# A routed second layer regrouped: from 79 visits of 128 slots to 64 rounds of two 64-slot half visits

### What does this kernel compute?

```python
x = x + tanh(g_xattn[0]) * long_convolution(ctx, ctx, layernorm(x))      # x: (8, 128, 256)
x = x + tanh(g_ffn[0]) * moe0(layernorm(x))                              # 8 experts, top 2, hidden 128, shared 512
x = x + tanh(g_xattn[1]) * causal_attention(layernorm(x), ctx, ctx)      # 16 heads
# moe1, on xf = layernorm(x) as 1024 tokens x 256
scores = sigmoid(xf @ w_router)                                          # 32 experts in 8 groups
combine = top 6 experts of the best 4 groups, weighted by their score    # (1024, 32)
eo = einsum("etm,emh->eth", silu(g) * u, down_w)                         # g, u: xf by gate_w, up_w, hidden 176
x = x + tanh(g_ffn[1]) * (einsum("te,eth->th", combine, eo) + shared(xf))
```

### What does the change do?

The slots are regrouped into half visits of 64, each of one expert: (6144 / 64 + 31) / 2, rounded up, makes 64 rounds of two half visits. In a round the first half visit's slots stand in columns 0 to 63 of TensorE's array and the second's in columns 64 to 127, each with its own expert's weights. A round has its own gathered tile, so there are 64 gathers where there were 48, 64 scatters where there were 79, and one table of 6 x 64 columns in place of the two (6 x 48 and 6 x 79). Gate and up weights of all experts are resident, three quarters of them loaded once the router's logits are there; the first half's are read in place, the second half's are copied by ScalarE in each round (128 x 704 words). Down weights are resident too; the second half's come by a DMA for each round into two buffers. The copy out of `x_all` by VectorE is gone. The end sums half of the six rows by products with the identity on TensorE and half on VectorE. Some products whose results nobody reads, in the earlier parts, have other shapes, and thirty such stand after the last round.

```diff
-NTILE = T * K1 // SLOTS
-NV = NTILE + E1 - 1
+PARTS = 2
+SUB = SLOTS // PARTS
+NR = -(-(T * K1 // SUB + E1 - 1) // PARTS)
...
+NXG, NXS, NY, NW = 7, 2, 5, 2
+SPARE = 8
+AHEAD = 2
+SUB_BITS, PART_BITS = SUB.bit_length() - 1, PARTS.bit_length() - 1
+CODE = E1 * SLOTS
...
+            def load_gate_up(n, k):
+                src = a["w1"][SHARED[1] + k * QTILES:SHARED[1] + (k + 1) * QTILES, :, n * P:(n + 1) * P]
+                dst = w_gu[:, n, k * QW:(k + 1) * QW].rearrange("p (t m) -> p t m", m=P)
+                sp.dma_start(dst, src.rearrange("t p m -> p t m")).then_inc(gate_up_in[k], 16)
...
+            def load_down(k):
+                rows = down_rows[SHARED[1] * P + k * QW:SHARED[1] * P + (k + 1) * QW, :]
+                sp.dma_start(w_down[0:MC, k * QE:(k + 1) * QE, :].rearrange("p e (c d) -> p (e c) d", c=KT),
+                             rows.rearrange("(n p) d -> p n d", p=MC)).then_inc(down_in[k], 16)
...
+            sp.wait_ge(L[1]["logits"], 1)
+            for k in range(QUARTERS):
+                for n in range(2):
+                    load_gate_up(n, k)
+            for k in range(QUARTERS - 1):
+                load_gate_up(2, k)
+            sp.wait_ge(L[1]["comb_ready"], 1)
+            sp.dma_start(token_rows[:, D:ROW].rearrange("(b s) e -> s b e", b=B), comb).then_inc(comb_kept, 16)
+
+
+            def second_down(j):
                 k = j % NW
                 if j >= NW:
                     sp.wait_ge(y2_done, j - NW + 1)
-                e = sp.value_load(visit_expert_id[j:j + 1, 0:1], min_val=0, max_val=E1 - 1)
-                sp.dma_start(wd[k][0:MC], down_rows[bass.ds(e * M1 + SHARED[1] * P, M1), :].rearrange("(c p) d -> p c d", c=KT)).then_inc(wt_in[k], 16)
-
-            sp.wait_ge(L[1]["logits"], 1)
-            load_quarter(0)
-            sp.wait_ge(L[1]["comb_ready"], 1)
-            sp.dma_start(token_rows[:, D:ROW].rearrange("(b s) e -> s b e", b=B), comb).then_inc(comb_kept, 16)
-            sp.wait_ge(expert_ready, 3)
-            sp.wait_ge(L[1]["x_full"], 4)
-            sp.wait_ge(L[1]["logits"], 1)
+                e = sp.value_load(visit_expert_id[j:j + 1, 1:2], min_val=0, max_val=E1 - 1)
+                sp.dma_start(d_second[k][0:MC], down_rows[bass.ds(e * M1 + SHARED[1] * P, M1), :].rearrange("(c p) d -> p c d", c=KT)).then_inc(wt_in[k], 16)
+
+            sp.wait_ge(L[1]["y_bank"], 2 * KT)
+            load_gate_up(3, 0)
+            sp.wait_ge(comb_kept, 16)
+            sp.wait_ge(hotU_ready, GROUPS_B)
+            load_down(0)
+            load_gate_up(2, QUARTERS - 1)
+            load_down(1)
+            sp.wait_ge(expert_ready, 1)
+            sp.wait_ge(L[1]["yT_ready"], B // 2)
             for j in range(NW):
-                visit_weights(j)
-            sp.wait_ge(visits_ready, 1)
-            load_quarter(1)
-            sp.wait_ge(scatter_ready, 1)
+                second_down(j)
             sp.wait_ge(owners_ready, 1)
-            sp.wait_ge(x_new, 12)
-            for k in range(2, QUARTERS):
-                for t in range(QTILES):
-                    load_part(k, t)
-                    if t % 2 == 1:
-                        visit_weights(NW + (k - 2) * (QTILES // 2) + t // 2)
-            for j in range(NW + 2 * (QTILES // 2), NV):
-                visit_weights(j)
+            for k in range(1, QUARTERS):
+                load_gate_up(3, k)
+                if k > 1:
+                    load_down(k)
+            for j in range(NW, NR):
+                second_down(j)
...
-                pool.indirect_dma_start(xg[k], None, token_rows, bass.IndirectOffsetOnAxis(ap=gather_ids[:, NTILE - 1 - j:NTILE - j], axis=0),
+                pool.indirect_dma_start(xg[k], None, token_rows, bass.IndirectOffsetOnAxis(ap=gather_ids[:, j:j + 1], axis=0),
...
+            def round_x(j):
                 act.wait_ge(xs_T, j + 1)
+                if j >= NXS:
+                    act.wait_ge(gu2_done, j - NXS + 1)
+                act.copy(xs[j % NXS], bank[XS_BANK[j % 2]][:, 0:D].rearrange("p (c s) -> p c s", c=KT)).then_inc(xs_out, 1)
+
+            def second_weights(j):
+                e = act.value_load(visit_expert_id[j:j + 1, 1:2], min_val=0, max_val=E1 - 1)
+                act.wait_ge(gate_up_in[last_expert(j) // QE], 16 * NB)
+                if j == 0:
+                    act.wait_ge(scatter_ready, 1)
+                if j >= 2:
+                    act.wait_ge(gu2_done, j - 1)
+                act.copy(w_second[j % 2], w_units[:, bass.ds(e, NB, E1), :]).then_inc(second_ready, 1)
+
...
+            act.wait_ge(expert_ready, 1)
+            round_x(0)
+            second_weights(0)
+            round_x(1)
+            second_weights(1)
+            round_silu(0)
+            for j in range(NR + 1):
+                if j + 2 < NR:
+                    second_weights(j + 2)
+                if j + 1 < NR:
+                    round_silu(j + 1)
+                if j + AHEAD < NR:
+                    round_x(j + AHEAD)
                 if j > 0:
+                    round_y(j - 1)
...
-            def tile_weight(j):
-                k, c = j % NXG, NV - 1 - j
+            def slot_weights(j):
+                k = j % NXG
                 dve.wait_ge(xg_in[k], 16 * (j // NXG + 1))
                 if j >= 2:
                     dve.wait_ge(slot_weighed, j - 1)
-                dve.tensor_tensor_reduce(weighed_slot[j % 2][:], xg[k][:, D:ROW], slot_hot[:, c, :], 1.0, 0.0, ALU.mult, ALU.add,
-                                         slot_weight[:, c:c + 1]).then_inc(slot_weighed, 1)
-
-            def visit_weight(j):
-                c = NV - 1 - j
-                mine = slot_hot[:, c, 0:1]
-                mine = bass.AP(mine.tensor, mine.offset, [mine.ap[0], [E1 + 1, E1]])
-                dve.wait_ge(slot_weighed, min(j + 1, NTILE))
-                if j >= 2:
-                    dve.wait_ge(ys_ready, j - 1)
-                    dve.wait_ge(weight_ready, j - 1)
-                dve.tensor_tensor_reduce(weighed_visit[j % 2][:], slot_weight[:, c:c + E1], mine, 1.0, 0.0, ALU.mult, ALU.add,
-                                         weight[j % 2][:]).then_inc(weight_ready, 1)
-
-            def visit_x(j):
-                i = dve.value_load(visit_tile_id[j:j + 1, 0:1], min_val=0, max_val=NTILE - 1)
-                dve.wait_ge(xs_out, min(j + 1, NTILE))
-                if j >= 2:
-                    dve.wait_ge(gu2_done, j - 1)
-                dve.tensor_copy(xs[j % 2], x_all[:, bass.ds(i, 1), :, :].rearrange("p o c s -> p (o c) s")).then_inc(xs_ready, 1)
+                dve.tensor_tensor_reduce(weighed_slot[j % 2][:], xg[k][:, D:ROW], slot_hot[:, j, :], 1.0, 0.0, ALU.mult, ALU.add,
+                                         weight[:, j:j + 1]).then_inc(slot_weighed, 1)
...
-                dve.tensor_reduce(pair_sum[:, b], pair_in[:, b].rearrange("p k d -> p d k"), AX.X, ALU.add).then_inc(pairs_added, 1)
-                dve.wait_ge(x_new, 12)
+                for k in range(K1 // 2, K1):
+                    dve.wait_ge(x_new, 12 + (K1 // 2) * b + k - K1 // 2)
+                    dve.tensor_tensor(X[:, b], X[:, b], pair_in[:, b, k], ALU.add).then_inc(x_new, 1)
+                dve.wait_ge(x_new, 12 + (K1 // 2) * (b + 1))
                 dve.wait_ge(pairs_added, b + 1)
-                dve.tensor_tensor(X[:, b], X[:, b], pair_sum[:, b], ALU.add).then_inc(out_ready, 1)
+                dve.tensor_tensor(X[:, b], X[:, b], bank[b][:, 0:D], ALU.add).then_inc(out_ready, 1)
...
-            slot_table(bank[0][:, 0:K1 * NTILE], NTILE, hotW, tokW, tokW_ready).then_inc(slots_ready, 1)
-            slot_table(bank[1][:, 0:K1 * NV], NV, hotV, tokV, tokV_ready).then_inc(visits_ready, 1)
-            keep_clock(3, 3, w_raw[:, 0, 0:HALF])
+            pe.wait_ge(L[1]["h_done"], turn(2, 1))
+            empty = cmask[:].rearrange("p h s -> p (h s)")[:, 0:K1 * NR]
+            slots = bank[1][:, 0:K1 * NR]
+            pe.matmul(slots, zeros_bf[:], empty, start=True, stop=False, skip_group_check=True)
+            for b in range(B):
+                g, c = b // GB, (b % GB) * K1
+                pe.wait_ge(hotU_ready, g + 1)
+                pe.wait_ge(tokV_ready, b + 1)
+                for i in range(K1):
+                    pe.matmul(slots[:, i * NR:(i + 1) * NR], hotU[g][:, :, c + i], tokV[g][:, :, c + i],
+                              start=False, stop=False, skip_group_check=True)
+            pe.matmul(slots, zeros_bf[:], empty, start=False, stop=True, skip_group_check=True).then_inc(slots_ready, 1)
+            keep_clock(20, 3, cmask[:].rearrange("p h s -> p (h s)"), ident_bf)
...
-                u = pe.value_load(visit_unit_id[j:j + 1, 0:1], min_val=0, max_val=2 * KT * E1 - 3 * QE - 1)
-                pe.wait_ge(xs_ready, j + 1)
-                pe.wait_ge(quarter_in[min(j, E1 - 1) // QE], 16 * QTILES)
+                e = pe.value_load(visit_expert_id[j:j + 1, 0:1], min_val=0, max_val=E1 - 1)
+                pe.wait_ge(xs_out, j + 1)
```

(112 more changed lines are left out.)

245 lines of the change are left out of this document (88 added, 157 removed).

### What did one profiled run look like?

The page is one execution under the profiler, slowest core; times in us unless marked ns, Lnnn a source line. Parts: engine busy times, 40 slices in busy tenths (PEclk is TensorE's granted clock), DMA queues, the critical chain, the costliest instruction groups (busy, mean ns, idle before and its releaser), DMA issues.

```text
span 572.4 us, 9486 instructions
## 1 busy us (share of the span) xinstructions
PE 504.3 (88%) x2376; PEld 360.4 (63%) x2384; DVE 362.8 (63%) x1063; ACT 215.2 (38%) x433; POOL 194.1 (34%) x191
## 2 busy tenths in 40 slices
PE   6999789999999699999889997899999999999400
PEld 2444468788887367778777765577767666677300
DVE  6699865456666977788699754344545444444298
ACT  0930045443443445566535333334434433333200
POOL 2577502000000000013331547577777744444300
PEclk9999989999999999999999599899999999999855
DMA  7322200233311000002170499965555534334491
GB/s 248 103 53 79 81 1 28 86 111 128 102 63 57 0 2 1 0 0 66 42 198 10 134 296 299 285 194 180 182 166 179 172 127 136 133 129 136 144 410 52
DMA packets 58611, 68.86 MB, mean 120 GB/s; under 512 B 6509, under 2 KB 50141, under 8 KB 58437
## 3 DMA queue, kind: packets, MB, share of 16 engines
q1 hardware_dynamic: 49253, 46.83, 26.7%
q0 software_dynamic: 6096, 17.44, 9.3%
q10 hardware_dynamic: 3216, 4.06, 2.2%
HBM read 55.67 MB, written 12.64 MB: 119 GB/s over the span
## 4 chain that ended last, share of the span: by engine, by line
PE 62%; DVE 19%; issue 8%; DMA 5%; POOL 2%; ACT 2%; DVEq 1%; POOLq 0%; SPq 0%
PE psum L1421 14%; PE psum L1670 12%; PE psum L1689 9%; PE psum L1441 5%; DVE mem L1341 4%; PE psum L1581 4%; DMA xh<-token_rows,V_words 4%; PE psum L1591 3%; DVE mem L876 3%; PE psum L1679 2%; PE psum L1646 2%; PE psum L1604 2%; PE psum L1361 2%; DVE mem L1234 1%; POOL pair_rows L530 1%
## 5 line engine op out<-in xcount | busy, mean ns | idle before, releaser
L1670 PE MATMUL psum<-mem 128*128 x316 | 109.5, 469 | 1.8 <-issue 0.8
L530 POOL DMA_INDIRECT pair_rows<-mem,V_words x79 | 79.8, 1010 | 73.6 <-ACT mem L787 55.3
L1689 PE MATMUL psum<-mem,V_words 88*128 88x256 f32 x316 | 82.2, 382 | 4.6 <-issue 2.8
L511 POOL TENSOR_TENSOR w_lo<-w_raw,w_hi 128x512 fp32r<-128x512 f32 (+1 forms) x13 | 13.9, 1092 | 185.7 <-ACT w_hi L626 158.0
L1670 PEld LDWEIGHTS psum<-mem 128*128 128x128 f32 x316 | 57.0, 190 | 30.1 <-issue 10.0
L787 ACT ACTIVATE mem<-psum,weight 128x256 f32<-128x256 f32 x79 | 37.5, 474 | 64.7 <-PE psum L1689 64.7
L1109 DVE COPY mem<-x_all 128x256 f32 x79 | 24.9, 315 | 58.1 <-PE psum L1670 46.1
L1689 PEld LDWEIGHTS psum<-mem,V_words 88*128 88x128 f32 x316 | 53.8, 190 | 11.1 <-issue 4.4
L525 POOL DMA_INDIRECT xh<-token_rows,V_words x48 | 50.6, 1054 | 28.0 <-DVE V_words L1035 13.0
L1421 PE MATMUL psum<-xT_hi,w_hi 128*128 128x512 f32 x120 | 49.1, 409 | 4.4 <-DVE mem L1136 2.9
L780 ACT ACTIVATE V_words<-psum 128x176 f32<-128x176 f32 x79 | 25.1, 317 | 63.4 <-PE psum L1670 63.4
(11 more groups left out here) (222 smaller groups left out, 936.7 us busy)
## 6 DMA issues: line engine op xcount, KB each, us to landing
mem<-in_w_dram SPq DMA_DIRECT2D x79, 176.0 KB
mem<-in_w_dram SPq DMA_DIRECT2D x44, 256.0 KB, 5.9
mem<-pair_rows SPq DMA_DIRECT2D x8, 768.0 KB, 9.2
w_raw<-in_w_dram SPq DMA_DIRECT2D x13, 384.0 KB, 3.0
mem<-comb_rows SPq DMA_DIRECT2D x8, 512.0 KB, 3.6
mem<-lag_rows_dram SPq DMA_DIRECT2D x16, 128.0 KB, 2.9
pair_rows<-mem,V_words POOLq DMA_INDIRECT x79
V_words<-in_ctx_v_dram ACTq DMA_DIRECT2D x1, 1088.0 KB, 6.2
```

Of the source, the lines that this page charges most:

```text
L530: pool.indirect_dma_start(pair_rows, bass.IndirectOffsetOnAxis(ap=scatter_ids[:, j:j + 1], axis=0), ys[j % NY], None, bounds_check=K1 * T ...
L1670: mm = pe.matmul(bank[GU_BANK[j % 2]][:, 0:2 * M1].rearrange("p (n m) -> p n m", n=2), xs[j % 2][:, c, :], wq_units[:, bass.ds(u + c * QE, ...
L1689: mm = pe.matmul(bank[Y_BANK[j % 2]][:, 0:D], hTs[j % 2][0:MC, c, :], wd[k][0:MC, c, :], start=c == 0, stop=c == KT - 1)
```

### What were the times without the change?

| | |
|---|---|
| median of three executions | 577.83 us |
| the profiled execution, its own time | 574.12 us |
| its span in the trace | 572.4 us |
| granted TensorE clock, mean | 0.948 |
| busy: TensorE, VectorE, ScalarE, GpSimd | 504.3, 362.8, 215.2, 194.1 us |
| one visit with a transposed tile, TensorE, at 337 to 339 us | gate-up 1.18, transposes 0.22 and 0.22, down 0.86 us |
| ScalarE in a visit, mean of one (400 to 535 us) | output of 256 words 0.474, silu of 176 words 0.318, copy of a tile of 256 words 0.373 us |
| ScalarE, silu of 512 words in the dense part | 0.598 us |
| loads of the pair rows at the end | 8 of 768 KB, 9.2 us each to landing |

### Did it help?

The kernel now needs 0.58% more time.

The changed kernel takes 580.32 us (median of 18 executions, 578.03 to 585.35) against 577.06 us for the kernel before (18 executions, 574.45 to 579.99) in the same comparison: a ratio of 1.0058, with a 95% interval of 1.0037 to 1.0078. It is slower by half a per cent, clear of the noise but too little to matter. The profiled execution took 579.3 us, its span is 577.6 us, and the mean granted clock of TensorE is 0.956.

What follows compares the result with a forecast made beforehand. TensorE was taken to bound the kernel in the second layer's visits. Rounds ending at 510 us instead of 535 (-25) and a shorter end (-10) gave -35 us: 543 us, range 526 to 562.

Steps and rivals of the forecast that it cites:

- rounds that begin 5 us earlier: Start of the rounds: one table in place of two lets them begin some 5 us earlier, at 329 us.
- 2.7 us a round: Steady rounds: TensorE about 2.5 us, ScalarE 2.0 us before register loads and waits, GpSimd close; 2.7 us each, 173 us.
- 8 us of waits at the start of the rounds: First rounds: 8 us of waits, where the second table's down loads queue behind 5 MB of weights.
- an end 10 us shorter: After the rounds: halved work on two engines leaves the 6.3 MB load, 15 us; about 10 us less.
- products early in the kernel before, on the two halves of the array: Warm-up products: eight records on each half start within 2.1 us, about 0.30 us a pair, like one full-width record.

### Why was the prediction wrong?

It forecast 543 us (526 to 562) and the time was 580.3. It gave four terms: rounds that begin 5 us earlier, 2.7 us a round, 8 us of waits at the start of the rounds, an end 10 us shorter.

**The main cause.** The step that failed is the third: "8 us of waits at the start, where the second table's down loads queue behind 5 MB of weights". The place was right; the term was too small by 22 us. The changed kernel fetches 176 KB of down weights for the second half visit of each round, into two buffers, and SyncE has to issue these loads between and behind resident weights in pieces of 0.7 and 1.4 MB, some 5 MB of them ahead of round 2's. TensorE stood 6.3 us before the down product of round 0 and 23.6 us before that of round 2, 30 us in all. Taking away these small loads, by a copy on VectorE from the resident weights, brought the kernel from 580.3 to 546.6 us; the copy in the first sixteen rounds alone brought it to 553.2 us. So 27 us of the 34 lie in the first sixteen rounds, where the large loads are moving.

**Why 8 us was too little.** The prediction allowed for bytes ahead in a queue. It left out that the issue itself is held: SyncE, which issued a load in 0.33 us when little was outstanding, stood up to 7.45 us in one issue, so that the load that could go at 344 us went at 356.7 and landed at 373.1 us. And two buffers leave some 4 us for a load that needed 8 to 16 us while the engines were full: at 469 us, with nothing large under way, one of 3.8 us already came 0.45 us late. The queue was not all: on ScalarE's own queue the loads still took 8 us, and with the small loads put between the large ones the kernel took 570.9 us, some three tenths of the way. Issuing from ScalarE made it 593.6 us, since 0.54 us of issue and another register load of 0.28 us fell into each round of ScalarE's list, and rounds then took 3.3 us.

**Why the wait is not a matter of volume.** With the copies the DMA engines were 83 to 100% busy from 344 to 368 us with the same large pieces (the resident weights come in quarters, each of eight experts), and TensorE was 100% busy beside them. Volume showed itself in a wait of 5.6 us for a gate-up part and the slow products behind it. The kernel before moved its quarters at 280 to 315 GB/s from 328 to 368 us, in pieces of 256 KB, with three buffers and its own small loads spread between them, and had five visits done by 350 us and fourteen by 380; the changed kernel had two rounds done by 350 us and four by 380. Neither a third buffer nor smaller pieces for the changed kernel was tried by itself, so what either is worth stays open.

**2.7 us a round.** The steady round took 2.79 us, 6 us over all rounds. The forecast argued from products early in the kernel before, on the two halves of the array, that two of them pass in the time of one. That held: eight half records took 1.19 us, like four full ones. What those products could not show is a round that goes from half-array products to full transposes and back. It took 0.3 us more than a visit did, and with products at full width undisturbed rounds took 2.5 us. About 0.1 us of the 0.3 lies between gate-up and the first transpose, whose weight load no longer ran ahead; that the whole 0.3 us is the change of shape, and not in part the halves themselves, is argued and not shown. The Trainium skill says in "TensorEngine Tiling (Array Packing)", section "Key Properties": "Mode switching requires drain". The trace is in keeping with it, with 1.28 us from gate-up to the transposes in place of 1.18, and 0.28 and 0.31 in place of 0.22 and 0.22.

**Later rounds.** Nothing was forecast for them. The loads for single rounds cost some 7 us there too: with copies in all rounds in place of the first sixteen the kernel took 6.6 us less. In the trace of the changed kernel, the last two rounds waited 1.2 and 1.4 us for their down weights, and the 57 rounds from 379 to 543 us took 2.87 us in the mean, 5 us more than at 2.79 us each; one wait of 0.45 us at 473 us for such a load is in them.

**Start and end.** Both terms held in size. The first gate-up product began at 327.9 us, 6.2 us earlier (5 forecast); that the single table brought this was not tested apart from the other edits of the earlier parts. From the last output to the end it took 27.1 us instead of 35.7, 8.6 us less (10 forecast), and with all six rows summed on VectorE again the changed kernel took 588.0 us, 7.7 us more. As forecast, the end is now bound by the loads of the pair rows: the last of them lands 15.25 us after its issue.

**The sum.** The rounds were forecast at 181 us and took 222.6. Of these 42 us, 22 are the two waits beyond the 8 allowed, 6 the longer round, 5 the uneven rounds and 3 the waits of the last two rounds. The other 6 are products that TensorE ran at half its clock behind its waits: the first two gate-ups took 4.9 us where two take 2.6, and behind each of the two large waits a down and a gate-up took 1.8 to 2.1 us more than at full clock (1.97 and 2.11 us in the chain at 373.4 us, 1.01 and 1.19 at 378). Without the small loads the kernel took 546.6 us, within the range that was forecast.

### What carries over to other kernels?

When work is made denser, ask what has to be fetched for each step and what else is moving then: a load is judged by its latency beside the largest backlog of that time, here 8 to 16 us against 2.8 us alone, and by the buffers that cover it, not by its bytes. If the data is already on the chip, a copy by an engine that waits anyway (0.42 us of VectorE here) can be worth more than a better order of the queue, as it was here. A probe of one new form in isolation shows its own speed, not that of a step in which it stands between other forms.

### What did the runs show of the hardware?

- The issue of a DMA on SyncE took longer with much outstanding: 0.33 us when quiet, 6.0 and 6.7 us for the same 176 KB behind megabytes, and up to 7.45 us for a large piece. An instruction list with large loads in front holds everything behind it, also what another engine waits for. On ScalarE's own queue, while SyncE's megabytes were moving, no issue of 176 KB took over 0.59 us.
- At the end of the quarters, from 360 to 368 us, only the last 1.4 MB of down weights (88 partitions) was left for the most part, and the engines were 0.77 busy at 144 GB/s, where loads over 128 partitions moved 290 GB/s. The finer slices of the kernel after, 2 us each from 300 us on:

```profile
DMA  9999999689998897799889889997787777720014
GB/s 290 290 291 290 291 278 230 160 152 214 201 202 267 240 221 172 177 230 188 178 226 299 222 164 185 208 265 171 229 178 140 141 151 145 173 51 17 0 42 139
```

  The share stays at 7 tenths for 10 us. The Trainium skill has a rule in "DMA: Bandwidth & Descriptors", section "Why a DMA increments its semaphore by 16 and not by 1" and what follows it: a transfer uses the largest number of engines up to 16 that divides the slowest dimension of both its sides, here the 88 partitions. For 88 that is 11 of 16, or 0.69, an estimate from that page. The trace is in keeping with it; no run here loaded the same weights over more partitions, so what that would have saved stays open.
- Two half-array products at a time pass in the time of one full product (eight in 1.19 us, as four), also with different weights streaming through the halves and with one of them addressed by a register. A round with them and full transposes between them took 0.3 us more than one at full width.
- GpSimd issues a gather in 1.04 us and a scatter in 1.03 us with 0.3 us between them: 2.68 us for a pair, which set most rounds of the kernel with products at full width.
